# A selective scan laid out by channel and state instead of by channel alone

### Which function is being tuned?

```python
x_inner = x @ x_proj_w.T
xc = silu(depthwise_conv(x_inner, conv_w, taps=4) + conv_b)      # [T, 512]
B = x @ B_proj_w.T ; C = x @ C_proj_w.T                          # [T, 16]
delta = softplus(x @ dt_proj_w.T + dt_proj_b)                    # [T, 512]
A = -exp(A_log)                                                  # [512, 16]
h  = exp(delta[:, :, None] * A) * h + delta[:, :, None] * B[:, None, :] * xc[:, :, None]
y  = einsum('ds,s->d', h, C) + D * xc                            # at each token
out = y @ out_proj_w.T
```

### What does the change do?

A unit is now four states of 32 channels: partition = channel x 4 + state. There are still 64 units of 128 x 1024, sixteen batches of four units; a batch covers the 128 channels of a block for four states.

- `dt` and `dt*x` are needed with every channel repeated on four partitions. 32 DMAs of 512 KB copy them from SBUF to SBUF (`spread`), into five slots of each; B and C are copied to all partitions by four DMAs of 512 KB each, once.
- The recurrence of three units in four is written over its own decay in PSUM, of which there are now two; VectorE multiplies those by C. The recurrence of every fourth unit goes to SBUF, and GpSimd multiplies it by C there.
- TensorE sums states with a 128 x 32 matrix, each unit of a batch into its own 32 rows of the sum.
- The convolution of blocks 1 to 3 is four matmuls with diagonal matrices for each half of the tokens, and the skip is a matmul with a diagonal matrix. ScalarE makes these matrices and moves `y` out of PSUM.

```diff
+QS, GC = 4, 4
...
-    NDEC, NU, NST, NGB = 1, 3, 3, 3
+    NQ = NS // QS
+    BATCHES = DB * NQ
+    UNITS = BATCHES * GC
+    NDEC, NU, NH_, NSLOT = 2, 3, 2 * GC, GC + 1
...
+            def spread(tile, plain, m, sems, cols=slice(0, T)):
+                width = cols.stop - cols.start
+                sp.dma_start(tile[:, m % NSLOT, cols], plain[rows_of(m % GC), cols].unsqueeze(1).to_broadcast([VW, QS, width]))\
+                    .then_inc(sems[m % NSLOT], 16)
...
+            broadcast(bq, 0, 0, b_first)
+            for half in range(2):
+                sp.wait_ge(dt_ready, half + 1)
+                spread(dtq, dt, 0, dtq_loaded, half_cols[half])
+                sp.wait_ge(dtx_ready, half + 1)
+                spread(dtxq, dtx, 0, dtxq_loaded, half_cols[half])
+            for m in range(1, GC):
+                spread(dtq, dt, m, dtq_loaded)
+                spread(dtxq, dtx, m, dtxq_loaded)
+                if m == 1:
+                    broadcast(cq, NS, 0, c_first)
...
+            for m in range(GC, DB * GC):
+                sp.wait_ge(dt_ready, done(d))
+                if m >= NSLOT:
+                    sp.wait_ge(decay_ready, last_of(m - NSLOT) + 1)
+                spread(dtq, dt, m, dtq_loaded)
+                sp.wait_ge(dtx_ready, done(d))
+                if m >= NSLOT:
+                    sp.wait_ge(in_ready, last_of(m - NSLOT))
+                spread(dtxq, dtx, m, dtxq_loaded)
...
         @block.gpsimd
+                nc.gpsimd.tensor_tensor(ins[:, n % NU, :], dtxq[:, (d * GC + g) % NSLOT, :], bq[:, sq, :], ALU.mult)\
+                    .then_inc(in_ready, 1)
+                if g == 2:
+                    weigh(n - 2)
...
         @block.vector
+                if on_pool(n):
+                    out = hc[:, n % NH_, :]
+                else:
+                    out = decays[n % NDEC][:, :]
+                nc.vector.tensor_tensor_scan(out, decays[n % NDEC][:, :], ins[:, n % NU, :], 0.0, ALU.mult, ALU.add)\
+                    .then_inc(scanned, 1)
...
+            for n in range(UNITS):
+                recur(n)
+                if not on_pool(n):
+                    weigh(n)
+                k, at = n // (NQ * GC) + 1, n % (NQ * GC)
+                if k < DB and at == SUM_AT:
+                    dve.wait_ge(soft_steps, soft_count(k, 4))
+                    nc.vector.tensor_tensor(dt[:, :], dt[:, :], soft[:, :], ALU.add).then_inc(dt_ready, 1)
...
         @block.tensor
+            def add(k):
+                d, sq = k // NQ, k % NQ
+                if sq == 0:
+                    ...
+                    for cols in half_cols:
+                        nc.tensor.matmul(psY[:, cols], skip_diag[:, :], xc[:, d, cols], start=True, stop=False)
+                pe.wait_ge(pool_weighed, k + 1)
+                pe.wait_ge(weighed, weighs(GC * k + GC - 1))
+                for cols in half_cols:
+                    for g in range(GC):
+                        mm = nc.tensor.matmul(psY[rows_of(g), cols], const.fold[:, :], hc[:, (GC * k + g) % NH_, cols],
+                                              start=False, stop=sq == NQ - 1)
+                mm.then_inc(summed, 1)
```

More of the change, by code:

```diff
@@ L165, in load @@
             (self.wo, "woT"), (self.win, "win"), (self.x_w, "x_wT"), (self.dt_w, "dt_wT"), (self.bc_w, "bc_wT"),
-            (self.conv_w, "conv_w"), (self.a, "a_log"), (self.out_w, "out_wT"))]
-        pairs += [(t[:, :], w[n]) for t, n in ((self.dt_b, "dt_b"), (self.conv_b, "conv_b"), (self.skip, "d_skip"))]
+            (self.conv_w, "conv_w"), (self.out_w, "out_wT"))]
+        pairs += [(t[:, :], w[n]) for t, n in ((self.dt_b, "dt_b"), (self.conv_b, "conv_b"), (self.skip, "d_skip"),
+                                               (self.a, "a_log"))]
         pairs.append((self.bout[:, :], w["bout"].rearrange("(o c) -> o c", o=1).to_broadcast([P, D])))
@@ L988, in selective_scan @@
[L988 to L992, removed]
+        soft, sig_pad = st.sb("soft", [P, T]), st.sb("sig", [P, PAD + T])
+        sig = sig_pad[:, PAD:PAD + T]
@@ new lines, in selective_scan @@
+        dt, dtx = st.sb("dt", [P, T]), st.sb("dtx", [P, T])
+        bq, cq = st.sb("bq", [P, NQ, T]), st.sb("cq", [P, NQ, T])
+        dtq, dtxq = st.sb("dtq", [P, NSLOT, T]), st.sb("dtxq", [P, NSLOT, T])
+        ins = st.sb("in", [P, NU, T])
+        hc = st.sb("hc", [P, NH_, T])
+        taps, skip_diag = st.sb("taps", [P, TAPS, P]), st.sb("skip_diag", [P, P])
+        norm = Norm(st, hc[:, 0:2, :].rearrange("p a (t c) -> p (a t) c", c=D))
+        bc = hc[0:2 * BC, NH_ - 1, 0:HALF]
+        decays = [st.ps(f"decay{i}", [P, PAIR]) for i in range(NDEC)]
@@ L993, in selective_scan @@
+        psY = st.ps("y_sum", [P, PAIR])
+        BANKS = {("dt", 0): decays[0], ("bc", 0): decays[1]}
         bank = lambda job: BANKS.get(job, psP)
@@ L1008, in selective_scan @@
         dtx_ready = st.sem("dtx_ready")
[L1009 to L1012, removed]
+        bc_stored = st.sem("bc_stored")
+        b_first, c_first = st.sem("b_first"), st.sem("c_first")
+        bc_loaded = [None] + [st.sem(f"bc_loaded{n}") for n in range(1, NQ)]
+        dtq_loaded = [st.sem(f"dtq_loaded{n}") for n in range(NSLOT)]
+        dtxq_loaded = [st.sem(f"dtxq_loaded{n}") for n in range(NSLOT)]
         decay_ready = st.sem("decay_ready")
@@ L1028, in selective_scan, with replicas, wait_rows @@
         half_cols = [slice(half * HALF, (half + 1) * HALF) for half in range(2)]
-        halves = [(slice(n * HALF, (n + 1) * HALF), slice(n * P // 2, n * P // 2 + ROWS)) for n in range(2)]
+        rows_of = lambda s: slice(s * VW, (s + 1) * VW)
+        split = lambda n: (n // (NQ * GC), n // GC % NQ, n % GC)
+        on_pool = lambda n: n % GC == 0
+        weighs = lambda n: n + 1 - (n // GC + 1)
+        last_of = lambda m: m // GC * NQ * GC + (NQ - 1) * GC + m % GC
+        def replicas(loaded, m):
+            return loaded[m % NSLOT], 16 * sum(2 if o == 0 else 1 for o in range(m % NSLOT, m + 1, NSLOT))
+        xin_count, conv_count = (lambda d: 2 * d + 1), (lambda d: 2 * d + 2)
+        def wait_rows(queue, first, sq):
+            if sq == 0:
+                queue.wait_ge(first, 16)
+            else:
+                queue.wait_ge(bc_loaded[sq], 2 * 16)
         @block.sync
@@ L1033, in _ @@
             sp.wait_ge(bc_ready, 1)
[L1034 to L1051, removed]
+            for half in range(2):
+                sp.dma_start(bc_rows[:, half_cols[half]], bc[half * BC:(half + 1) * BC, :]).then_inc(bc_stored, 16)
@@ new lines, in _ @@
+            sp.wait_ge(bc_stored, 32)
+            broadcast(bq, 0, 0, b_first)
+            for half in range(2):
+                sp.wait_ge(dt_ready, half + 1)
[7 more added lines that the diff above has]
+                    broadcast(cq, NS, 0, c_first)
@@ new lines, in _ @@
+            for n in range(1, NQ):
+                broadcast(bq, 0, n, bc_loaded[n])
+                broadcast(cq, NS, n, bc_loaded[n])
+            for m in range(GC, DB * GC):
+                d = m // GC
+                sp.wait_ge(dt_ready, done(d))
[6 more added lines that the diff above has]
+                spread(dtxq, dtx, m, dtxq_loaded)
@@ L1068, in _, with weigh @@
[L1068 to L1075, removed]
+            nc.gpsimd.memset(sig_pad[:, 0:PAD], 0.0).then_inc(pad_ready, 1)
+            def weigh(n):
+                pool.wait_ge(scanned, n + 1)
+                wait_rows(pool, c_first, split(n)[1])
+                nc.gpsimd.tensor_tensor(hc[:, n % NH_, :], hc[:, n % NH_, :], cq[:, split(n)[1], :], ALU.mult)\
+                    .then_inc(pool_weighed, 1)
@@ L1076, in _ @@
+            for n in range(1, UNITS):
+                d, sq, g = split(n)
+                if sq == 0:
+                    pool.wait_ge(*replicas(dtxq_loaded, d * GC + g))
+                if d == 0 and g == (1 if sq == 0 else 0):
+                    wait_rows(pool, b_first, sq)
                 if n >= NU:
                     pool.wait_ge(scanned, n - NU + 1)
[L1079 to L1083, removed]
-                    if n == DTX_AT[k]:
-                        pool.wait_ge(xc_ready, done(k))
-                        pool.wait_ge(dt_ready, done(k))
-                        if k >= NDX:
-                            pool.wait_ge(in_ready, (k - NDX + 1) * NS - 1)
-                        nc.gpsimd.tensor_tensor(dtx[:, k % NDX, :], dt[:, k, :], xc[:, k, :], ALU.mult).then_inc(dtx_ready, 1)
+                nc.gpsimd.tensor_tensor(ins[:, n % NU, :], dtxq[:, (d * GC + g) % NSLOT, :], bq[:, sq, :], ALU.mult)\
[3 more added lines that the diff above has]
+                k, at = n // (NQ * GC) + 1, n % (NQ * GC)
+                if k < DB and at == XC_AT:
+                    pool.wait_ge(silu_steps, silu_count(k, 3))
+                    nc.gpsimd.tensor_tensor(xc[:, k, :], xc[:, k, :], sig, ALU.mult).then_inc(xc_ready, 1)
+                if k < DB and at == DTX_AT:
+                    pool.wait_ge(xc_ready, done(k))
```

(249 more changed lines are left out.)

152 lines of the change are left out of this document (65 added, 87 removed).

### What does the profiler show before the change?

The page is one execution under the profiler, slowest core; times in us unless marked ns, Lnnn a source line. Parts: engine busy times, 40 slices in busy tenths (PEclk is TensorE's granted clock), DMA queues, the critical chain, the costliest instruction groups (busy, mean ns, idle before and its releaser), DMA issues. The chain is left out here.

```text
span 593.5 us, 5355 instructions; the slowest of 8 cores (583.6 to 593.5 us)
## 1 busy us (share of the span) xinstructions
PE 467.0 (79%) x1788; PEld 166.4 (28%) x1788; DVE 487.8 (82%) x478; ACT 278.9 (47%) x421; POOL 250.6 (42%) x184
## 2 busy tenths in 40 slices
PE   1945699999999999878666696778669676877787
PEld 1520022222222222343322232223213222322543
DVE  7249978988988971478789999999999999999464
ACT  1420167778778789415374433454335422332051
POOL 2550650002202000044157586766747676661070
PEclk9975589999999999889897888999989999999958
DMA  8367483032030000000069300000000000000002
GB/s 211 66 162 216 116 194 77 16 71 60 17 73 11 14 21 18 1 0 0 1 187 299 91 0 1 0 1 1 1 1 0 0 0 1 1 0 0 1 0 71
DMA packets 25563, 29.68 MB, mean 50 GB/s; under 512 B 7888, under 2 KB 21104, under 8 KB 25152
## 3 DMA queue, kind: packets, MB, share of 16 engines
q1 hardware_dynamic: 25536, 29.35, 19.0%
HBM read 21.99 MB, written 5.41 MB: 46 GB/s over the span
## 5 line engine op out<-in xcount | busy, mean ns | idle before, releaser
L1079 POOL TENSOR_TENSOR scan_in<-scan_dtx,scan_b 128x1024 f32<-128x1024 f32 x63 | 147.9, 2355 | 65.8 <-DVE scan_h L1147 58.1
L533 DVE TENSOR_REDUCE attn_maxima<-attn_p 128x1 f32<-128x1024 f32 x128 | 149.9, 1217 | 26.2 <-PE attn_p L697 24.0
L619 ACT ACTIVATE attn_probs<-attn_p 128x512 f32<-128x512 f32 x256 | 132.6, 624 | 66.0 <-PE attn_p L709 51.8
L1147 DVE TENSOR_TENSOR_SCAN scan_h<-scan_decay,scan_in 128x1024 f32<-128x1024 f32 x64 | 146.4, 2288 | 4.9 <-ACT scan_decay L1250 1.2
L1344 PE MATMUL scan_y_sum<-scan_hc,const_ident 128*128 128x512 f32 x256 | 135.9, 657 | 1.1 <-DVE y L1163 1.1
L1250 ACT ACTIVATE scan_decay<-y,const_a 128x1024 f32<-128x1024 f32 x64 | 71.6, 1118 | 137.8 <-DVE scan_h L1147 135.8
L1332 PE MATMUL scan_c_wide<-scan_c,const_pick 48*128 48x512 bf16 x128 | 25.8, 400 | 65.3 <-DVE scan_hc L1156 60.1
L1156 DVE TENSOR_TENSOR scan_hc<-scan_h,scan_c_wide 128x1024 f32<-128x1024 f32 x64 | 76.5, 1195 | 0.5 <-PE scan_c_wide L1332 0.5
L695 PE MATMUL attn_p<-attn_k,attn_q_lo 64*128 64x512 bf16 x128 | 54.9, 431 | 20.6 <-DVE attn_maxima L533 11.1
L723 PE MATMUL attn_p<-attn_probs,attn_v 128*32 128x512 f32 x512 | 69.1, 612 | 0.9 <-ACT attn_probs L619 0.8
L1344 PEld LDWEIGHTS scan_y_sum<-scan_hc,const_ident 128*128 128x128 f32 x256 | 45.5, 198 | 49.8 <-issue 48.7
(11 more groups left out here) (168 smaller groups left out, 509.6 us busy)
## 6 DMA issues: line engine op xcount, KB each, us to landing
scan_b<-b_rows SPq DMA_DIRECT2D x3, 2048.0 KB, 18.1
qk_parts<-attn_parts SPq DMA_DIRECT2D x16, 256.0 KB
attn_q_lo<-qk_parts SPq DMA_DIRECT2D x24, 128.0 KB, 3.1
attn_q_hi<-qk_parts SPq DMA_DIRECT2D x24, 128.0 KB, 3.4
attn_k<-qk_parts SPq DMA_DIRECT2D x24, 128.0 KB, 5.1
scan_b<-b_rows SPq DMA_DIRECT2D x4, 512.0 KB, 6.4
const_x<-x SPq DMA_DIRECT2D x2, 512.0 KB, 6.7
out<-const_x SPq DMA_DIRECT2D x4, 256.0 KB, 2.2
```

The source lines that it names most:

```text
L533: nc.vector.tensor_reduce(maxima[i][:, c:c + 1], psM[m % 2][:, :], AX.X, ALU.max, negate=True)\
L619: nc.scalar.activation(probs[s % 2][:, h, :], psT[BANK[GH * s + h]], ACT.Exp, scale=SCALE)\
L1079: nc.gpsimd.tensor_tensor(ins[:, n % NU, :], dtx[:, d % NDX, :], bb[:, s, :], ALU.mult).then_inc(in_ready, 1)
L1147: nc.vector.tensor_tensor_scan(h[:, n % NST, :], decays[:, n % NDEC, :], ins[:, n % NU, :], 0.0, ALU.mult, ALU.add).then_inc(scanned, 1)
```

### How long did it take before?

| | us |
|---|---|
| median of 3 executions (594.77 to 595.92) | 595.5 |
| the profiled execution | 595.31 |
| its span, slowest core | 593.5 |
| spans of the 8 cores | 583.6 to 593.5 |
| VectorE busy | 487.8 (82%) |
| TensorE matmuls busy | 467.0 (79%) |
| ScalarE busy | 278.9 (47%) |
| GpSimd busy | 250.6 (42%) |
| DMA moved | 29.68 MB |

### What did the forecast say?

VectorE was taken to bound the scan; 35 us removed less 17 us coming back (4 products, 8 start, 3 block changes and turns, 2 tail) gave a gain of 18 us: 578 us, range 567 to 592.

### Did it help?

Change in run time: +0.42%.

The kernel took 597.28 us (median of 20 executions) against 595.11 us before (20 executions beside it): ratio 1.0042, 95% interval 1.0028 to 1.0055. The forecast gain of 18 us did not come.

A forecast was written before the change was run, and what follows sets the result against it.

The forecast's parts named there:

- the rate put on the copies: Start of the scan: eight spreads and two copies, 5.2 MB, take 17.5 us at the best slice's 299 GB/s.
- a loss of 8 us at the start: First four units: 17.5 us of DMAs against about 13 us on VectorE; with the landing ahead of the first, 8 us.
- 3 us for block changes and GpSimd's turns: Within the scan: block changes and GpSimd's turns together give back an estimated 3 us of the gain.
- a rival with half the 299 GB/s and 610 us: Spreads from 32 partitions at half rate: 17 us more at start, later blocks 6 us over; about 610 us; slower 0.17.
- What VectorE loses: Scan: sixteen C products (19.1 us), nine full-width taps (11.5 us) and six skip halves (4.4 us) leave VectorE, 35.0 us.
- Between a recurrence and the product behind it: Scan: each kept C product directly follows its own recurrence, costing some 0.1 us each, 4 us in all.
- GpSimd as pacer: Scan: GpSimd's 85 operations of 2.355 us, 200 us, stay under VectorE's 206 us, pacing a batch only now and then.
- The tail: Scan's end: the last sums, and a feed-forward stage entered by a TensorE with little to do, give back 2 us.

### Why the forecast gain did not come

- **Main cause.** The copies that repeat dt and dt*x on four partitions read 32 adjacent partitions and, by themselves, ran at 196 GB/s with all 16 DMA engines busy (98%), so GpSimd's inputs and with them VectorE's recurrences waited for them at the start and at each change of block. With the source changed to every fourth partition over all 128 (the strided source), same bytes and same DMAs, they ran at 389 GB/s and the kernel took 0.9711 of the time before (interval 0.965 to 0.9772, median 579.57 us) instead of 1.0042. With only an eighth of the columns copied, the scan from its first recurrence to its last product took 214.2 us instead of 234.1; the strided source alone brought it to 217.2, so the source accounts for 17 of the 20 us that the copies cost there.
- **The step that failed** was the rate put on the copies: the forecast took the best slice's 299 GB/s, which copies from DRAM had reached, for copies within SBUF that read 32 partitions, and from it a loss of 8 us at the start and 3 us for block changes and GpSimd's turns. Measured were 196 GB/s, 14.4 us at the start (5.4 ahead of the first unit, 9.0 in the first four) and 7.9 us of waits at block changes. The forecast did name the mechanism, copies slowed because they leave 32 partitions, but as a rival with half the 299 GB/s and 610 us; it came at 0.66 of that rate (196/299), and at 597.
- **The sum.** Of the 19 us between forecast and result, the copies make 11 (6.4 at the start, 4.9 at block changes). By the medians of the cores, longer softplus sums make 4.2, the unchanged stage ahead of the scan 1.4, and the 48 C products that VectorE kept, 0.03 us longer each, 1.4. About 1 us is not placed.
- **What VectorE loses** was right in kind: sixteen C products, nine taps and the skips left it, and 28.2 us of busy time went (487.8 to 459.6), less than the 35.0 taken away. A C product kept costs 1.225 us instead of 1.195, and the softplus sums grew. Between a recurrence and the product behind it about 0.1 us was lost, as expected (2.40 us from the start of one to that of the other, where the recurrence takes 2.30).
- **Not foreseen: the softplus sum.** It was left out of the forecast as unchanged. Its three full-width additions took 4.9 us before and 9.1 us after (medians of the cores), since GpSimd, with sixteen more products, is now in a product whenever a sum starts, and the sum waits for its end. Before, in the second and third of the three, GpSimd was idle and the sum took 1.22 us; at the first it was busy, and the sum took 2.49.
- **GpSimd as pacer** was judged rightly: the forecast had it hold VectorE up only now and then. With the strided source it makes the same 85 products, 198.5 us of work, and VectorE waits for it 4.5 us in all, at the start.
- **The tail.** 2 us were allowed for the last sums and for a TensorE that had little to do. The stretch from the last product to the next stage's first sum grew from 4.8 to 6.5 us (median of the cores). On the profiled core TensorE was busy 16 of the 50 us to 550 instead of 38. From 545 to 556 us its granted clock was 0.50, the lower of its two levels (1.2 and 2.4 GHz), where it was 1.00 before, and the first eight matmuls of the next stage, the same in both kernels, took 3.46 us instead of 1.97.
- **Near the forecast by other terms.** With copies faster than the forecast assumed, the kernel with the strided source came to 579.57 us, close to 578, but part of that is luck: 5.8 us at the start (3.1 ahead of the first unit, 2.7 in the first four) where 8 were allowed, none at block changes where 3 were, and 2.9 us for the sums and 1.7 us for the unchanged stage, for which nothing was.
- **Open.** The stage ahead of the scan has the same code and took 30.2 us to the scan's norm instead of 28.8. Its granted clock from 260 to 285 us was 0.70 to 0.80 after and 0.93 to 0.98 before on the three cores compared. Why an unchanged stage is granted less was not tried, and neither was how much of the 3.1 us that the kernel with the strided source still loses ahead of its first unit comes from it. Whether the strided source gains by the reach of its partitions, or by having the source and destination of each row in the same group of four, is open too.

### What carries over to other kernels?

Price a copy by which partitions it reads and writes, not by its bytes alone: the 299 GB/s of copies from DRAM to all partitions did not hold for copies that read 32 adjacent ones. Where a block's layout is free, let each copy take every n-th partition instead of a block of adjacent ones; here that cost two constants and one matrix laid out anew and was worth 17 us of the scan. When work moves to GpSimd, look for VectorE instructions with both operands in SBUF: they lengthen by waiting, even if they are small.

### What did the runs show of the hardware?

Copies from SBUF to SBUF need not be slower than from DRAM: 389 GB/s at a DMA share of 1.02 when each reads every fourth partition, against 298 at 1.02 for a stretch in which mostly rows of DRAM were repeated on all partitions. With bytes, DMAs and destinations the same, 32 adjacent source partitions gave 196 GB/s at a share of 0.98.

A VectorE addition with both operands in SBUF, 8 columns wide, took 2.12 us and ended 0.03 us behind a GpSimd product that ran when it started; 1024 columns of it take 1.22 us when GpSimd is idle. It waits for the whole product instead of sharing with it. GpSimd's zeroing holds VectorE up as well: four normalizing operations took 9.72 us beside two zeroings of 4.36 us each, and 1.39 us without them. The page SBUF — State Buffer of the Trainium skill (section on who interferes with whom) says that a VectorE instruction with two SBUF inputs contends with a GpSimd instruction that reads SBUF, under a lock held for the whole instruction, and for the addition this trace agrees.
